# A chunk's decay column: read back by DMA from a row, or computed by eight products with ones

**Profiler page.** The page is one execution under the profiler, slowest core; times in us unless marked ns, Lnnn a source line. Parts: engine busy times, 40 slices in busy tenths (PEclk is TensorE's granted clock), DMA queues, the critical chain, the costliest instruction groups (busy, mean ns, idle before and its releaser), DMA issues.

```text
span 1468.8 us, 25176 instructions; the slowest of 8 cores (1453.0 to 1468.8 us)
## 1 busy us (share of the span) xinstructions
PE 1354.1 (92%) x8124; PEld 710.4 (48%) x8124; DVE 870.2 (59%) x1482; ACT 660.2 (45%) x1096; POOL 198.4 (14%) x225
## 2 busy tenths in 40 slices
PE   4998999788889988888987999999999999999999
PEld 2443444555565555555554444444444444444444
DVE  4765554477765677777874554455555454555542
ACT  2783233888788887878853211111122211111120
POOL 2010000122121111112221110110111110110110
PEclk9999999899999999999999999999999999999999
DMA  8688997467666666666647822334233313333222
GB/s 160 153 233 226 275 262 238 126 199 211 201 213 216 203 209 198 205 205 198 211 103 237 229 55 61 80 79 79 58 69 76 78 51 66 79 80 73 65 51 58
DMA packets 177824, 215.56 MB, mean 147 GB/s; under 512 B 108960, under 2 KB 131488, under 8 KB 176544
## 3 DMA queue, kind: packets, MB, share of 16 engines
q1 hardware_dynamic: 170768, 192.98, 46.6%
q0 software_dynamic: 6928, 20.97, 6.4%
HBM read 167.78 MB, written 29.36 MB: 134 GB/s over the span
## 4 chain that ended last, share of the span: by engine, by line
PE 67%; ACT 8%; DMA 8%; DVE 7%; issue 6%; SPq 2%; POOL 1%; DVEq 0%; ACTq 0%; POOLq 0%
PE ps L342 66%; DMA stg<-wdT 2%; ACT b_ok L1258 2%; ACT stg L1258 2%; DMA stg<-wgT 2%; DMA wf<-wfT 1%; DMA stg<-wuT 1%; DVE STf L856 1%; DVE b_ok L853 1%; PE ps L346 1%; DMA xin<-xr 1%; ACT b_e L1258 1%; DVE stB L912 1%; SPq L1686 1%; DVE nmax L984 1%
## 5 line engine op out<-in xcount | busy, mean ns | idle before, releaser
L342 PE MATMUL ps<-wgu,xnTb 128*128 128x512 fp8e4 x2048 | 447.3, 380 | 6.7 <-DVE gu L853 6.7
L342 PEld LDWEIGHTS ps<-wgu,xnTb 128*128 128x128 bf16 x2048 | 200.5, 98 | 248.6 <-issue 8.9
L1258 ACT ACTIVATE sg<-ps,ccol 128x512 f32<-128x512 f32 x128 | 86.0, 684 | 423.8 <-PE ps L342 423.7
L342 PE MATMUL ps<-wd,qT 128*128 128x512 fp8e4 x960 | 209.6, 379 | 0.0
L853 DVE TENSOR_TENSOR gu<-ps,sg 128x512 f32<-128x512 f32 x128 | 88.3, 690 | 185.8 <-PE ps L342 169.8
L342 PEld LDWEIGHTS ps<-wd,qT 128*128 128x128 bf16 x960 | 93.9, 98 | 113.3
L1258 ACT ACTIVATE stg<-stg,wsc 128x1024 f32<-128x1024 f32 x96 | 109.9, 1145 | 33.2 <-DMA stg<-wuT 13.2
L1554 POOL CAST b_s<-STf 128x512 bf16<-128x512 f32 x64 | 46.0, 722 | 416.3 <-DVE STf L856 416.3
L923 DVE TENSOR_REDUCE part<-stg 128x1 f32<-128x1024 f32 x59 | 71.6, 1219 | 48.2 <-DMA stg<-wgT 31.3
L912 DVE TENSOR_SCALAR stB<-stg 128x1024 fp8e4<-128x1024 f32 x96 | 69.1, 720 | 50.4 <-ACT stg L1258 50.0
L1086 DVE TENSOR_REDUCE ccol<-gu 128x1 f32<-128x512 f32 x128 | 87.8, 686 | 13.7 <-DVE gu L853 0.5
(11 more groups left out here) (142 smaller groups left out, 2005.3 us busy)
## 6 DMA issues: line engine op xcount, KB each, us to landing
stg<-wgT SPq DMA_DIRECT2D x64, 512.0 KB, 6.6
stg<-wuT SPq DMA_DIRECT2D x64, 512.0 KB, 5.9
stg<-wdT SPq DMA_DIRECT2D x64, 512.0 KB, 5.1
xin<-xr SPq DMA_DIRECT2D x32, 512.0 KB, 4.2
xin<-xp SPq DMA_DIRECT2D x16, 512.0 KB, 5.5
gu_s<-stB SPq DMA_DIRECT2D x64, 128.0 KB, 5.9
at_s<-b_wo SPq DMA_DIRECT2D x32, 256.0 KB, 2.3
wgu<-gu_s POOLq DMA_DIRECT2D x8, 1024.0 KB, 18.2
```

Source lines behind the costliest of these rows:

```text
L342: return e.matmul(out=out, lhsT=lhsT, rhs=rhs, start=start, stop=stop, skip_group_check=True)
L1258: return e.activation(out=out, in_=in_, func=func, **kw)
```

**Timings so far.**

| what | before |
|---|---|
| median of 3 runs | 1472.68 us (1472.66 to 1474.17) |
| the profiled execution | 1470.32 us, span of its slowest core 1468.8 us |
| TensorE / VectorE / ScalarE busy, whole span | 92% / 59% / 45% |
| TensorE busy, 550 to 760 us (stages) | 181.18 of 210.00 us |
| TensorE busy, 760 to 1469 us (FFN) | 691.23 of 709.00 us |
| DMA share, 550 to 760 us and 760 to 1469 us | 0.63 and 0.35 |

**Task.**

```python
xn = layernorm(x)                                   # x: 4 x 4096 x 1024
q, k, v = silu(xn @ Wq.T), silu(xn @ Wk.T), silu(xn @ Wv.T)   # 4 heads of 256
f = log_sigmoid(xn @ Wf.T) / 8
s = 1 - exp(f)
# token by token, g = exp(f):
S1 = S1 * g[None, :] + k[:, None] * s[None, :];   ok = q @ S1
S2 = S2 * g[:, None] + s[:, None] * v[None, :];   ov = softmax(ok) @ S2
x = x + (rmsnorm(silu(ov)) * g_w) @ Wo.T + bitlinear_ffn(xn)  # 1024 -> 4096 -> 1024
```

**Modification.** The eight products with ones (`dc_` on TensorE) and the exponential that read them (`dc_` on ScalarE) are gone. SyncE stores row 127 of `b_df` to DRAM (4 KB) after the second half of `b_df` is written, and later loads it as a column: 128 partitions x 8 values. `up_` waits for that load. The wait of the softplus on the earlier products is gone, the second `ov_` product of chunk 0 waits for `st_out`, and that of later chunks for `wo`. The exponential that writes `b_df` gets a wait for the row's store two chunks earlier.

```diff
...
# TensorE
-            def dc_(c):
-                if c == 0:
-                    q.wait_ge("st_out", 8)
-                else:
-                    q.wait_ge("wo", 2 * (c - 1))
-                    if c == 1:
-                        q.wait_ge("dc", 1)
-                q.wait_ge("f_sp", 2 * c + 2)
-                for j in range(8):
-                    p = mm(bank[7][:, 2 * j:2 * j + 2], b_sp[:, j * 128:(j + 1) * 128], ones2,
-                           True, True)
-                p.then_inc(S["dc_ps"])
...
-                elif c < NO - 1:
-                    q.wait_ge("dc", c + 2)
+                elif c == 0:
+                    q.wait_ge("st_out", 8)
                 else:
                     q.wait_ge("wo", 2 * c)
...
                 GS_(f, 1)
                 up_(c, 3)
-                dc_(f)
                 ov_(c, 0, 5)
...
# VectorE, up_
-                q.wait_ge("dc", c + 1)
+                q.wait_ge("dcol", 16 * (c + 1))
...
# ScalarE
                 q.wait_ge("f_e", 2 * c + h + 1)
-                q.wait_ge("dc_ps", c)
...
                     q.wait_ge("qt", 2 * (c - 2) + h + 1)
+                    q.wait_ge("drow", 16 * (c - 1))
                 act(b_df[s][:, hsl(h)], g, AF.Exp, scale=-0.125).then_inc(S["df"])
...
-            def dc_(c):
-                s = c % 2
-                q.wait_ge("dc_ps", c + 1)
-                q.wait_ge("up", 8 * (c - 1))
-                act(dcol[:, s * 8:s * 8 + 8],
-                    bank[7][:, 0:16].rearrange("p (j two) -> p j two", two=2)[:, :, 0],
-                    AF.Exp, scale=-0.125).then_inc(S["dc"])
...
# SyncE
+            def dcol_store(c):
+                q.wait_ge("df", 2 * c + 2)
+                e.dma_start(out=d_dc[c:c + 1, :], in_=b_df[c % 2][127:128, :]
+                            ).then_inc(S["drow"], 16)
+
+            def dcol_load(c):
+                o = (c % 2) * 8
+                q.wait_ge("drow", 16 * (c + 1))
+                q.wait_ge("up", 8 * (c - 1))
+                e.dma_start(out=dcol[:, o:o + 8], in_=d_dc[c].rearrange("(g p) -> p g", p=128),
+                            allow_slow_non_contiguous=True).then_inc(S["dcol"], 16)
...
             for i in range(6):
                 bg(("P", i))
+                if i == 1:
+                    dcol_store(0)
+                if i == 3:
+                    dcol_load(0)
             for s in range(NO - 1):
-                w = s - 1
+                f, w = s + 1, s - 1
...
                 bg((s, "up3"))
+                if f < NO - 1:
+                    dcol_store(f)
                 bg((s, "up4"))
                 if s + 2 < NO:
                     own_transpose(s + 2)
...
                 bg((s, "k0"))
+                if f < NO - 1:
+                    dcol_load(f)
                 bg((s, "ov1"))
```

More of the change, by code:

```diff
@@ L30 @@
     "wtot", "wmm", "wscale", "scaled",
-    "f_ps", "f_e", "f_sp", "g_ps", "suf_ps", "dc_ps", "dc", "e1", "di", "df", "ds",
+    "f_ps", "f_e", "f_sp", "g_ps", "suf_ps", "e1", "di", "df", "ds",
     "st", "w", "q_ps", "q", "k_ps", "k", "v_ps", "v", "kt_ps", "kt",
@@ L38 @@
 DMA_SIGNALS = (
-    ["x0", "x1", "t0", "t1", "a0", "a1", "y0", "y1", "gw", "wd"]
+    ["drow", "dcol", "x0", "x1", "t0", "t1", "a0", "a1", "y0", "y1", "gw", "wd"]
     + ["tile%d" % i for i in range(4)] + ["store%d" % i for i in range(4)]
@@ L160, in build_nc @@
     d_at = nc.dram_tensor("at_s", [TOWN, D], F32).ap()
+    d_dc = nc.dram_tensor("dc_s", [NO, D], F32).ap()
     d_gu5 = d_gu.rearrange("p (s m k f) -> p s m k f", s=8, m=2, k=8)
@@ L744, in tensor_program @@
             GS_(0, 1)
-            dc_(0)
             for h in range(2):
```

**After the run.** Change in run time: +0.70%.

The changed kernel takes 1484.04 us (median of 5 runs), the kernel before 1474.17 us beside it: ratio 1.0070, 95% interval 1.0056 to 1.0083. It is slower by 10 us, less than the forecast 15. Both samples held disturbed runs; the ratio is that of the undisturbed ones.

The account below looks back on a forecast made before the run. No engine full in the mixer's stages; its products and the weight tiles loaded, scaled and stored beside them pace it together. 1472.7 - 10 + 30, near 1492, shaded to 1488 us for early DMA slack; range 1460 to 1520.

Parts of the forecast that it names:

- a small gain of TensorE time: Mixer's fifteen pipelined stages: 104 tiny products removed in 13 stages, 1.14 us of TensorE a stage; 10 us off in all.
- a delay of the weight tiles: Mixer stages: next weight tiles queue behind the column load and ScalarE already waits for them; 30 us on, slower 0.60.
- the column itself would be in time, some 15 us ahead of its use: Column load in each stage: needed only some 15 us later, so its own latency is hidden.
- about 0.7 us of the 1.3 reach the end, 15 x 0.7 = 10 us off: TensorE in the mixer stages: it stands still elsewhere, so only about 0.7 of 1.3 us removed a stage counts.
- the load keeps the 16 DMA engines busy for about 4 us: Column load behind the transpose: 1,024 values of 4 bytes, about 4 us in proportion to the transpose's 1,344 packets in 5.4.
- of the 4 us I let 2 reach the stage: 30 us on: Weight tiles behind the column load: 2 of its 4 us delay each stage, 15 x 2 = 30 us added.
- shaded to 26 us of cost for slack early in each stage: Total: the sum near 1492 us lowered to 1488, as DMA has slack early in each stage to catch up.
- The rival of the clock: TensorE: the loss comes from a clock that falls when the products are gone; named with the experiments, no chance given.

**Why the prediction held, and where its sums were off.**

- **The cause.** The change made the kernel 0.7% slower (1474.17 to 1484.04 us) because the column load breaks into 1,024 packets of 4 bytes and is issued in front of a burst of weight tile loads, which then land later. With the load alone left out the kernel took 1471.2 us, so the load costs about 14 us. With the same 4 KB in 128 pieces of 32 bytes it took 1473.88 us. With the same 1,024 packets issued some 10 us earlier in the stage, where the DMA share is 0.19 to 0.40, beside the products kept, the ratio to the kernel before was 0.9978, against 1.0088 with the load in its place behind the transpose. What is lost is the work of DMA engines that are full: in the 12 us from the transpose on they move 286 GB/s before, 263 after and 289 without the load, which by estimate is 1.0 us a stage, and the load costs 0.9. ScalarE's wait for tiles agrees: 32.0 us as a mean of eight cores before, 47.9 after, 32.1 without the load, 32.2 with the load in the quiet stretch. These sums scatter by some 4 us.
- **Direction: right.** The prediction weighed a small gain of TensorE time against a delay of the weight tiles, and expected the delay to win. It did. That the column itself would be in time, some 15 us ahead of its use, held as well: in one stage it was issued at 542.61 us and landing takes 5.5 us, while the next state update starts at 559.58, and no state update waits for it.
- **The gain was mis-sized.** The step "about 0.7 us of the 1.3 reach the end, 15 x 0.7 = 10 us off" failed. With the products, the store and the load all left out the ratio was 0.9972, and with the store kept 0.9975: a gain of about 4 us (1 to 7 by the interval), 0.3 us a stage of the 1.3 removed. The kernel that keeps every product and has its load in the quiet stretch read 0.9978, so the gain may also be nothing. TensorE idles 12% of the stages before (416.38 of 475 us busy on one core); that it spends the time given back in its next wait would explain the small gain, but no run shows that. A share of one half was a guess that no row supported.
- **The cost was mis-sized too.** Two steps of it failed. The first was that the load keeps the 16 DMA engines busy for about 4 us. With the load in a queue of its own its packets took 1.9% of 475 us on these engines, 9 us for 14 loads or 0.65 us each. The 4 us were scaled from the transpose's time from issue to landing, and that is mostly not busy time: the load landed in 5.5 us in front of the tile loads, in 3.5 us (median) in the quiet stretch, and still in 4.8 us in its old place as 128 pieces. The second was "of the 4 us I let 2 reach the stage: 30 us on". The load costs 13 us when added to the kernel before (1487.53 us) and 14 us when taken from the changed one, so 0.9 us a stage. That is no half of the busy time but all of it and a little more, as it falls where the engines are full. An occupancy six times too large and a share too small made 2 us of what is 0.9.
- **Luck in the total.** The sum was shaded to 26 us of cost for slack early in each stage. The two errors, 6 us of gain and 12 us of cost too much, partly cancelled: 15 us forecast, 10 measured.
- **Packets, not bytes.** The load in 128 pieces of 32 bytes cost about 3 us in all in place of 14 (1473.88 us against 1471.2 without the load), and noise does not separate that from nothing. It is the cut into small pieces that costs, not the 4 KB; number and size of the pieces changed together. The Trainium skill, page "DMA: Bandwidth & Descriptors", section "Rules for kernel authors", says that a strided last dimension lowers to one descriptor per element and should be made contiguous. The trace agrees: 14,588 more packets for 14 loads and their stores.
- **The queue.** A tile load right behind the column load took 1.2 us to issue in the changed kernel (median of 81), and up to 4.61 us in the kernel with products and load both, where the usual is 0.33. With the load issued by ScalarE, in another queue, SyncE's tile load behind `xin` took 0.39 us to issue (median), as before the change, but the kernel took 1480.6 us, ratio 1.0041: some 10 of the 14 us stay. The same page of the Trainium skill, section "Issuing engines are not separate DMA queues", says that DMAs of different issuing engines run on the same 16 engines and interleave. The trace agrees with that in the main, 10 of the 14 us. The load was also issued 1.3 us earlier in that kernel, so the other 4 us are not shown to be the queue's.
- **The rival of the clock.** Over the stages the granted clock, as a mean of eight cores, was 0.966 before and 0.963 after, means that lie between the two levels of 1.2 and 2.4 GHz. Without the load it was 0.959 and that kernel was the faster one, so a clock that falls when the products are gone is not the cause. How much of the 14 us passed through TensorE standing still and then being granted less clock was not separated.

**What to carry to other kernels.**

A transfer's bytes say little of its cost: 4 KB in 1,024 pieces cost 14 us over 15 loads, in 128 pieces about 3 us. Its place says as much: look in the trace for what is issued right behind it, whether the DMA engines are full there and whether some engine already waits for them, and put scattered transfers in a stretch where DMA is idle. Check that the data exist by then and that their use comes late enough: the quiet place tested here comes after the first two updates that need the column, so it would have to be used with another order of the stage. Do not take the time from issue to landing for the time that a transfer keeps the engines busy: here they were 5.5 and 0.65 us. Products removed from an engine that idles elsewhere in the same stage should be priced by the waits around them, not by their busy time: here 17 us of TensorE time were worth some 4 us or less.

**What the runs showed of the hardware that was not expected.**

- The engine that issues DMAs is held up behind a scattered transfer, not at it: in the changed kernel the load's own issue took 0.38 us (median), and the tile load behind it 1.2 us. Behind the same bytes in 128 pieces it took 0.37 us.
- 15 loads of 1,024 packets each cost 13 to 14 us in front of other transfers and nothing that shows in an idle stretch, some 10 us earlier in the stage.
- 14,560 packets of a scattered load took 1.9% of 475 us on 16 engines, so by estimate about 10 ns of one engine each.
- With the load in a second hardware queue, fed by ScalarE and issued 1.3 us earlier, 10 of the 14 us of cost were left.
